# An attention kernel of two layers: GpSimd sums the exponentials of two query chunks, and projections change blocks

**Profiler page.** How to read it: one execution, slowest core, us unless ns; L and a number is a source line. 1 busy time by engine, 2 the same in 40 slices (tenths; PEclk the granted TensorE clock), 3 DMA queues, 4 the chain that set the end, 5 groups by cost and what they waited for, 6 DMA issues and landing times.

```text
span 644.0 us, 7098 instructions; the slowest of 8 cores (637.3 to 644.0 us)
## 1 busy us (share of the span) xinstructions
PE 588.7 (91%) x2510; PEld 455.6 (71%) x2510; DVE 514.5 (80%) x631; ACT 504.6 (78%) x696; POOL 237.0 (37%) x108
## 2 busy tenths in 40 slices
PE   4998999999999999988788967999899989999996
PEld 3786777777777777745467945777687867887885
DVE  3899999999999999997499866999567676666334
ACT  4986999999999999997475526778577868886553
POOL 0951555556565656552044454566100000000000
PEclk9999999999999999998897976999899999999999
DMA  8200000000000000072000000000100010002000
GB/s 239 76 1 1 0 1 1 2 0 1 0 2 0 1 0 2 0 193 69 0 1 2 0 1 0 1 1 0 18 17 33 1 42 8 0 2 49 2 0 34
DMA packets 5364, 12.86 MB, mean 20 GB/s; under 512 B 1232, under 2 KB 1488, under 8 KB 5328
## 3 DMA queue, kind: packets, MB, share of 16 engines
q1 hardware_dynamic: 5328, 12.40, 6.7%
HBM read 10.29 MB, written 2.11 MB: 19 GB/s over the span
## 4 chain that ended last, share of the span: by engine, by line
PE 40%; ACT 30%; DVE 17%; issue 10%; DMA 1%; POOL 0%; SPq 0%; DVEq 0%; ACTq 0%; POOLq 0%
PE ps L715 21%; ACT phi L863 13%; ACT xs L855 6%; ACT ring_values L855 5%; DVE plo L1315 5%; DVE unit_neg L1225 4%; PE ps L709 3%; PE ps L615 3%; PE ps L472 3%; ACT prob L855 3%; PE ps L561 2%; PE ps L522 2%; PE ps L541 2%; PE ps L668 2%; DVE first_neg L1219 1%
## 5 line engine op out<-in xcount | busy, mean ns | idle before, releaser
L1315 DVE TENSOR_TENSOR plo<-prob,phi 128x1024 fp32r<-128x1024 f32 x64 | 99.4, 1554 | 38.0 <-ACT prob L972 38.0
L541 PE MATMUL ps<-phi,v_low 128*128 128x512 f32 x256 | 108.4, 424 | 10.8 <-POOL plo L1042 7.6
L522 PE MATMUL ps<-ks,qs 128*128 128x512 f32 x256 | 102.5, 400 | 1.0 <-DVE v_low L1089 0.8
L541 PE MATMUL ps<-plo,v_low 128*128 128x512 f32 x256 | 101.5, 397 | 0.0
L522 PE MATMUL ps<-v_low,qs 128*128 128x512 f32 x256 | 100.7, 393 | 0.0
L965 ACT ACTIVATE phi<-ps 128x1024 fp32r<-128x1024 f32 x64 | 65.5, 1023 | 36.9 <-PE ps L709 36.9
L1225 DVE TENSOR_REDUCE unit_neg<-ps 128x1 f32<-128x1024 f32 x48 | 58.6, 1221 | 42.9 <-PE ps L615 42.9
L931 ACT ACTIVATE ps<-ps,unit_neg 128x1024 f32<-128x1024 f32 x48 | 52.2, 1088 | 37.4 <-DVE unit_neg L1225 37.4
L541 PEld LDWEIGHTS ps<-phi,v_low 128*128 128x128 f32 x256 | 48.7, 190 | 36.9 <-POOL plo L1042 18.4
L715 PE MATMUL ps<-phi,v_low 128*128 128x512 f32 x256 | 71.5, 404 | 2.8 <-DVE att L1373 1.5
L715 PE MATMUL ps<-phi,v_high 128*128 128x512 f32 x256 | 70.3, 400 | 0.0
(11 more groups left out here) (146 smaller groups left out, 1170.8 us busy)
## 6 DMA issues: line engine op xcount, KB each, us to landing
xs<-x_in SPq DMA_DIRECT2D x16, 512.0 KB, 5.7
y_out<-xs SPq DMA_DIRECT2D x8, 256.0 KB, 2.1
att<-z_dram SPq DMA_DIRECT2D x4, 256.0 KB, 4.2
att<-w_parts SPq DMA_DIRECT2D x1, 384.0 KB, 11.9
att<-w_parts SPq DMA_DIRECT2D x1, 256.0 KB, 4.3
wo0s<-w_o SPq DMA_DIRECT2D x1, 128.0 KB, 11.5
ident<-identity SPq DMA_DIRECT2D x1, 64.0 KB, 8.2
z_dram<-rzg SPq DMA_DIRECT2D x4, 2.0 KB, 1.4
```

The lines of the kernel that those rows point to most:

```text
L522: last = mm(dst[:, j, :], qs[:, t * P:(t + 1) * P], k0[:, cols(n)], start=k0 is ks, stop=k0 is k0lo)
L541: last = mm(ps[:, n % 2, :], v0[:, 2 * u + j, :], part[:, i % SLOTS, j * BANK:(j + 1) * BANK], start=u == 0 and j == 0 and part is phi, st ...
L1315: nc.vector.tensor_tensor(plo[:, u % SLOTS, :], prob[:, u % SLOTS, :], phi[:, u % SLOTS, :].bitcast(F32), ALU.subtract).then_inc(s1_lo, 1)
```

**Starting point.**

| what | value |
|---|---|
| median of 3 runs | 644.63 us (642.99 to 645.52) |
| profiled execution, its own time | 645.77 us |
| span of its slowest core (core 0), granted clock | 644.0 us, 0.972 |
| span of the other cores | 637.3 to 643.9 us |
| busy: PE, DVE, ACT, POOL | 588.7, 514.5, 504.6, 237.0 us |
| 300 to 305, 305 to 310, 310 to 320 us (end of layer one), granted clock | 0.66, 0.82, 0.92 |
| 376 to 382, 390 to 400, 456 to 464 us, granted clock | 0.82, 0.65, 0.85 |
| POOL's sums of the first chunk | 388.2 to about 453.8 us |
| one late step of PE (474.28 to 478.00 us) | 3.72 us |
| pair's maximum on DVE, pair's exponential on ACT, mean | 1221, 1088 ns |

**Computes.**

```python
def _L0(x, Wq, bq, Wk, bk, Wv, bv, Wo, bo, gamma):
    energy = jnp.einsum('bcn,bcm->bnm', q, k)
    att = softmax(energy.reshape(b, hw * hw)).reshape(b, hw, hw)   # over the whole matrix
    out = conv1x1(jnp.einsum('bcm,bmn->bcn', v, att), Wo, bo)
    return gamma[0] * out + x

def _L1(x, Wq, bq, Wk, bk, Wv, bv, gamma):
    energy = jnp.einsum('bdi,bdj->bij', q, k)
    attention = softmax(energy, axis=-1)                           # row by row
    out = jnp.einsum('bcj,bij->bci', v, attention)
    return gamma[0] * out + x
```

**Change tried.** GpSimd now sums the exponentials of chunks one and two; the pairs of chunk two are only reduced to maxima on DVE, and ACT's exponentials with sums are left to the pairs of chunks three and four. No pair is made ahead of step 0; steps 5 and 10 make two instead. DVE adds the two halves of each sum of GpSimd, PE sums it over the partitions. Chunks one and two are moved out of PSUM unscaled, and scaled and stored during chunk three. The rounded row maxima come from a second reduction in place of a copy. The rows of ones in `ks` are set by GpSimd near the end of layer one. In the tail of layer one, projections and ACT's moves change blocks. The diff, cut:

```diff
-WO_AT = {BLOCKS - 18: 0, BLOCKS - 13: 3, BLOCKS - 11: 4, BLOCKS - 9: 5, BLOCKS - 7: 6, BLOCKS - 5: 1, BLOCKS - 3: 2}
+ONES_AT = BLOCKS - AHEAD + 2
+WO_AT = {BLOCKS - 18: 0, BLOCKS - 13: 3, BLOCKS - 12: 4, BLOCKS - 8: 5, BLOCKS - 6: 6, BLOCKS - 4: 1, BLOCKS - 2: 2}
 WO_ORDER = list(WO_AT.values()) + [NC - 1]
 WO_BANK = {0: 2, 3: 4, 4: 6, 5: 4, 6: 6, 1: 4, 2: 6, NC - 1: 2}
-WO_MOVE_AT = {BLOCKS - 6: 3, BLOCKS - 4: 4, BLOCKS - 2: 5, BLOCKS - 1: 6}
+WO_MOVE_AT = {BLOCKS - 10: 3, BLOCKS - 8: 4, BLOCKS - 6: 5, BLOCKS - 4: 6}
...
-FIRST_SUM_AT = PAIRS + 1
-FIRST_OUT_AT = PAIRS + 6
-Z_ORDER = [1, 0, 2, 3]
+DOUBLE = (5, 10)
+def pairs_of(step):
+    if step >= ROWS_AT:
+        return [g for g in [step + LEAD] if g < QC * GROUP]
+    first = GROUP + step + len([d for d in DOUBLE if d < step])
+    return [first, first + 1] if step in DOUBLE else [first]
+SUMMED = 2
+SUM_AT = 1
+SCALED_AT = {2 * PAIRS + 3: (0, 0), 2 * PAIRS + 5: (0, 1), 2 * PAIRS + 8: (1, 0), 2 * PAIRS + 10: (1, 1)}
+Z_ORDER = [0, 2, 1, 3]
...
+def summed_at(step, after):
+    n, u = divmod(step, PAIRS)
+    return n - 1 if u == after and 1 <= n <= SUMMED else None
...
-        zacc = att[:, 0:WIDE]
+        def zacc(n):
+            return att[:, n * 3 * WIDE:(n * 3 + 1) * WIDE]
         zrow = att[:, 2 * WIDE:3 * WIDE].rearrange("p (s n) -> p s n", s=2)
-        raw = att[:, WIDE:2 * WIDE].rearrange("p (h n) -> p h n", h=CT)
+        def raw(n):
+            return att[:, (1 - n % 2) * WIDE:(2 - n % 2) * WIDE].rearrange("p (h n) -> p h n", h=CT)
...
-                    if n == NC - 1 and t == 1:
-                        pe.wait_ge(p1_vhi, NC - 1)
-                        if not values_on_pool(NC - 2):
-                            pe.wait_ge(*values_done(NC - 2))
-                        pair(GROUP, 6)
...
-            def step_pair(step):
-                g = step + LEAD
-                if g < QC * GROUP:
-                    pe.wait_ge(pair_free, g - GROUP)
-                    if step == FIRST_SUM_AT:
-                        pe.wait_ge(s1_sum, PAIRS)
-                        for q in range(TPC):
-                            for half in range(2):
-                                start = half * BANK + q * P
-                                last = mm(ps[:, 6, q:q + 1], zacc[:, start:start + P], ones[:],
-                                          start=half == 0, stop=half == 1)
-                        last.then_inc(first_sum, 1)
-                        pe.wait_ge(z_recip, z_count(0))
-                    pair(g, 6)
+            def step_pair(g):
+                if g == GROUP:
+                    pe.wait_ge(p1_vhi, NC)
+                elif g <= SUMMED * GROUP:
+                    pe.wait_ge(pair_max, g - GROUP)
+                else:
+                    pe.wait_ge(pair_free, g - SUMMED * GROUP)
+                pair(g, 6)
+            def sum_over_keys(n, bank):
+                pe.wait_ge(sum_halves, n + 1)
+                for q in range(TPC):
+                    last = mm(ps[:, bank, q:q + 1], zacc(n)[:, q * P:(q + 1) * P], ones[:], start=True, stop=True)
+                last.then_inc(sum_keys, 1)
...
+                        if summed_at(step, SUM_AT + 1) is not None:
+                            pe.wait_ge(z_recip, z_count(n - 1))
...
-            pe.wait_ge(pair_free, 1)
-            pair(GROUP + 1, 6)
...
-                if SLOTS <= step < PAIRS + SLOTS:
+                if SLOTS <= step < SUMMED * PAIRS + SLOTS:
...
-            sum_pair(GROUP + 1, 6)
             for n in range(QC):
                 final = n == QC - 1
                 for u in range(PAIRS):
...
                         exp1((u + 1) % PAIRS, n + (u + 1) // PAIRS)
                     if u == ROWS_AT and not final:
                         insert_rows(n + 1)
-                        share_z(n + 1)
-                    if step + LEAD < QC * GROUP:
-                        sum_pair(step + LEAD, 6)
+                        if n + 1 >= SUMMED:
+                            share_z(n + 1)
+                    for g in pairs_of(step):
+                        if g >= SUMMED * GROUP:
+                            sum_pair(g, 6)
...
+                if i == ONES_AT:
+                    pool.wait_ge(s0_energy, BLOCKS)
+                    pool.wait_ge(*hi_done(max(j for j in range(i) if hi_on(j) == ON_POOL)))
+                    pool.wait_ge(*lo_done(max(j for j in range(i) if lo_on_pool(j))))
+                    settled(pool)
+                    nc.gpsimd.memset(ks[K1:K1R, :].bitcast(F32), 1.0).then_inc(ones_set, 1)
+                    pool.wait_ge(ones_set, 1)
...
-            settled(pool)
-            nc.gpsimd.memset(ks[K1:K1R, :].bitcast(F32), 1.0).then_inc(ones_set, 1)
-            pool.wait_ge(ones_set, 1)
-            low_values1(NC - 2)
-            for u in range(PAIRS):
-                pool.wait_ge(s1_prob, u + 1)
+            for step in range(SUMMED * PAIRS):
+                n, u = divmod(step, PAIRS)
+                if step == SLOTS:
+                    low_values1(NC - 2)
+                pool.wait_ge(s1_prob, step + 1)
                 if u == 0:
                     settled(pool)
-                    nc.gpsimd.tensor_scalar(zacc, prob[:, 0, :], 1.0, 0.0, ALU.mult, ALU.add).then_inc(s1_sum, 1)
+                    nc.gpsimd.tensor_scalar(zacc(n), prob[:, 0, :], 1.0, 0.0, ALU.mult, ALU.add).then_inc(s1_sum, 1)
                     continue
-                pool.wait_ge(s1_sum, u)
-                nc.gpsimd.tensor_tensor(zacc, zacc, prob[:, u % SLOTS, :], ALU.add).then_inc(s1_sum, 1)
+                pool.wait_ge(s1_sum, step)
+                nc.gpsimd.tensor_tensor(zacc(n), zacc(n), prob[:, u % SLOTS, :], ALU.add).then_inc(s1_sum, 1)
...
+                nc.vector.tensor_reduce(neg_rows[:, :, 0], units, AX.X, ALU.min).then_inc(rows_hi, 1)
                 dve.wait_ge(rows_max, n + 1)
-                nc.vector.tensor_copy(neg_rows[:, :, 0], row_neg[:]).then_inc(rows_hi, 1)
...
+            def scale_late(n, k):
+                dve.wait_ge(z_in, 16 * (n + 1))
+                dve.wait_ge(y_scaled, n * CT + k + 1)
+                nc.vector.tensor_tensor(by_tile(raw(n)[:, k, :]), by_tile(raw(n)[:, k, :]), z_by_tile(n),
+                                        ALU.mult).then_inc(late_scaled, 1)
+                dve.wait_ge(late_scaled, n * CT + k + 1)
+                add_out(n, k)
...
+                    if summed_at(step, SUM_AT) is not None:
+                        dve.wait_ge(sum_keys, n)
+                        over_z(n - 1, ps[:, 2 * (u % 2), 0:TPC])
...
+                    if len(pairs) == 2:
+                        reduce_pair(pairs[1], 6)
+                    if u + 1 == PAIRS and SUMMED <= n + 1 < QC:
+                        sum_z(n + 1)
+                    if summed_at(step, SUM_AT - 1) is not None:
+                        dve.wait_ge(s1_sum, n * PAIRS)
+                        half = zacc(n - 1)
+                        nc.vector.tensor_tensor(half[:, 0:BANK], half[:, 0:BANK], half[:, BANK:2 * BANK],
+                                                ALU.add).then_inc(sum_halves, 1)
+                    if step in SCALED_AT:
+                        scale_late(*SCALED_AT[step])
...
+                    if n < SUMMED:
+                        nc.vector.tensor_copy(raw(n)[:, k, :], ps[:, 4 + k, :]).then_inc(y_scaled, 1)
+                    else:
+                        nc.vector.tensor_tensor(by_tile(raw(n)[:, k, :]), by_tile(ps[:, 4 + k, :]), z_by_tile(n),
+                                                ALU.mult).then_inc(y_scaled, 1)
...
-            reduce_pair(GROUP, 6)
             low1(0, 0)
-            reduce_pair(GROUP + 1, 6)
...
```

More of the change, by code:

```diff
@@ L253, in build @@
         rz = sb("rz", [P, TPC], F32)
-        rzg = sb("rzg", [P, 2, TPC], F32)
+        rzg = sb("rzg", [P, QC, TPC], F32)
         z_dram = nc.dram_tensor("z_dram", (QC, P, TPC), F32, kind="Internal").ap()
@@ L376, in build @@
         s1_first = sem("s1_first")
-        first_sum = sem("first_sum")
-        first_scaled = sem("first_scaled")
+        sum_halves = sem("sum_halves")
+        sum_keys = sem("sum_keys")
+        late_scaled = sem("late_scaled")
         s1_av = sem("s1_av")
@@ L438, in z_over @@
                 sp.wait_ge(z_scale, z_count(n))
-                sp.dma_start(z_dram[n], rzg[:, n % 2, :]).then_inc(z_out, 16)
-                sp.wait_ge(z_out, 16 * z_count(n))
+                sp.dma_start(z_dram[n], rzg[:, n, :]).then_inc(z_out, 16)
+                sp.wait_ge(z_out, 16 * (n + 1))
                 if n >= 2:
@@ L445, in z_over, with store @@
                              z_dram[n].rearrange("q t -> (q t)").partition_broadcast(P)).then_inc(z_in, 16)
[L447 to L451, removed]
+            def store(n):
                 for k in range(CT):
@@ L455, in _ @@
                     sp.dma_start(out[:, n, k, :], xs[:, n, k, :]).then_inc(out_stored, 16)
+            z_over(0)
+            z_over(1)
+            store(0)
+            z_over(2)
```

(69 more changed lines are left out.)

**Forecast.** It took DVE, busy without a gap while GpSimd sums, to bound steps at 3.88 us, against 3.72 where PE sets the pace. Terms: -5 - 8.5 - 2 - 1.3 + 2.5 + 2.4 + 1 = -10.9 us, about 634 us, range 628 to 641.5.

**Effect.** New time over old: 0.9721, so faster.

The kernel after takes 626.83 us (median of 4) against 644.63 us: the ratio to the kernel before is 0.9721, 95% interval 0.9685 to 0.9758, so it is 16 to 20 us faster. I forecast 634 us (628 to 641.5). The direction held, the size did not: about 18 us came instead of 10.9. In some executions one half of the chip had a lower clock: ratios leave these out (except that of run 4, where one of the four executions, 638.0 us, is counted; the others took 629.15 to 630.74 us), and the traces of runs 3, 4 and 5 are read on the six other cores, lines on core 0.

A forecast was written before the change was run, and what follows sets the result against it.

The forecast's parts named there:

- relieving ACT: Layer two: ACT, spared 16 exponentials, sets the pace nowhere, so that alone gives nothing.
- Chunk two: Layer two's second chunk: 2.5 us lost to slower steps, 1 us to half sums and reciprocals, 1.3 us gained from scaling.
- The start of layer two: Copy replaced, no pair made ahead: first energies at about 378.5 instead of 384.9 us, 8.5 us gained in all.
- the last chunks: Chunks three and four: no loss counted; chunk one's scaling spread over chunk three, where DVE has slack.
- Tail of layer one: End of layer one: earlier moves and later projections take away PE's waits of 5.8 us, of which 5 are kept.
- The two pairs inside chunk one: Two pairs from ahead of the loop now lie on DVE inside chunk one: 2.4 us lost.
- End of chunk one: PE's wait for a pair (1.62 us) and part of the low clock behind it go: 2 us gained.
- The contention: Chunk two: GpSimd's sums slow DVE's subtraction, so steps last 3.88 instead of 3.72 us: 2.5 us lost.
- the scaling: Chunk one's scaling, which stopped PE 1.3 us in chunk two, is spread over chunk three: 1.3 us gained.
- Half sums and reciprocals: Added work for the sums and reciprocals: 1 us lost.
- The way to the other side: GpSimd slows every DVE operation of chunk two, steps grow 0.8 us: 649 us; slower by over 0.5% had chance 0.04.

The follow-up runs named there:

- run 4: Kernel after, but rounded row maxima come from a copy again and GpSimd's last subtraction for the values stands ahead of the loop again: 630.0 us, ratio 0.9778.
- runs 3, 4 and 5: 3: kernel after, pairs 16 and 17 made ahead of step 0, 629.03 us; 4: 630.0 us; 5: as 3, GpSimd sums chunk one alone, 629.54 us.

**Why the prediction was right in its direction and wrong in its size.**

**What made the kernel faster.** Two places did. The first is the tail of layer one. With the moved projections alone the kernel before went from 646.21 to 637.31 us (ratio 0.9856), half of the gain and the largest part that one run isolates; in the full change 2.3 us of this are lost again to an early fill of the ones. ACT moved a finished projection out of its bank only after PE had come to need the bank; PE waited 2.39, 2.19 and 1.26 us, and on the slowest core ran at clocks of 0.66 to 0.92 meanwhile. The second is layer two: behind layer one's end the middle core takes 308.65 instead of 319.4 us. Of these 10.75 us, 2.75 go back when the rounded maxima are copied again and GpSimd's last subtraction stands ahead of the loop; 2.4 go back when the new order of the pairs and GpSimd's second chunk of sums are taken out together, and neither gives anything alone. The other 5.6 us remain. The traces put them at the ends of chunks one and two (2.0 and 1.9 us), at the scaling of chunk one (1.5) and at PE's sum over the partitions for chunk one (1.3), less 1.2 us lost in the last two chunks; no run isolates these.

**GpSimd's sums of chunk two, the change's headline, were never the main cause.** With sums of chunk one alone the kernel took 630.15 us, with the pairs' old order too 629.54, against 644.63 before and 626.83 after. The prediction said that relieving ACT gives nothing by itself, as ACT sets the pace nowhere. With the pairs made ahead that holds: 629.03 us with ACT relieved, 629.54 without. "Nowhere" was too strong: with two steps of two pairs each, PE waits 4.8 us for ACT unless it is relieved, and the kernel takes 630.15 instead of 626.83 us.

**Which steps failed.** Two terms of the sum were far off. Chunk two was counted as 2.2 us lost and gained 2.7, a difference of 4.9 us. The start of layer two was counted as 8.5 us and gave 12.5, a difference of 4.0 us. The steps with two pairs cost 2.1 us more than forecast, and the last chunks, counted as nothing, lost 1.6. The parts below are read on the slowest core of each trace, from 644.0 to 625.3 us.

**Tail of layer one: forecast 5 us, measured 5.7, by two errors that cancel.** The three waits were read rightly, and 5.8 us of them were cut to 5 "as ACT has its own work". The moves alone brought 7.6 us on the slowest core: 4.7 to 7.7 us where the clock had stayed full, 9.2 and 9.7 us on the two cores whose clock had fallen to 0.66. The prediction named this clock but left it out of the sum. Against this stood a cost that it left out altogether: the early fill of the ones on GpSimd (3.52 us) held a copy on DVE, 3.04 us instead of 0.69, PE waited 3.24 us behind it, and the clock was 0.80 for the next 10 us on the slowest core (1.00 on two others). With the fill alone put back behind the values of layer two, layer one ended at 312.65 instead of 315.0 us.

**Start of layer two: forecast 8.5 us, measured 12.5, from the row maxima to step 4 (12.2 on the middle core). The waits were the right ones; this term was sized too small.** The way to the first energies shrank by 6.8 us (8.6 to 1.8), near the 6.4 that the prediction has. What was too small is the part behind it: it kept 2 us for everything between step 0 and step 4, where the trace gives 5.3. Before, the second pair's wait of 3.33 us and matmuls at a clock of 0.50 to 0.65 both lay there; after, PE works densely from 373 us and the full clock is back at 376. A wait and the slow clock behind it were counted as one. Another 1.4 us, in no term of the forecast, came between layer one's end and the row maxima, where the slowest core before ran at 0.84 to 0.87 for 20 us; the middle core gained nothing there.

**The two pairs inside chunk one: forecast 2.4 us lost, measured 4.5 against the kernel before and 6.0 against the kernel after with both pairs made ahead.** DVE's time for two maxima was counted, PE's wait for the second one (2.06 us, behind a subtraction of 2.68) and the drop of the clock to 0.79 were not. One step lasted 7.61 instead of 3.73 us. What the pairs' new place won at the start, 8.2 us up to step 4, was mostly paid back here, 6.0 us up to step 16.

**End of chunk one: forecast 2 us, measured 2.5.** The wait of 1.62 us and its slow clock went.

**Chunk two: forecast 2.2 us lost on balance, measured 2.7 gained. The sign was wrong, and this is the largest error.** The contention was right: steps alternate between 3.74 and 4.02 us, 3.88 in the mean, and steps 20 to 31 lost 1.9 us by it. So was the scaling: step 25 lasts 4.01 instead of 5.27 us. Missed was that the chunk's own end had the same fault as that of chunk one: step 32 took 5.92 us before and 4.35 after. The prediction read the wait of 1.62 us at the first boundary and did not look whether it comes at the second, where the trace has the same 1.62 us. Half sums and reciprocals, counted as 1 us lost, gave time back: PE's sum over the partitions for chunk one takes eight matmuls in 0.95 us instead of sixteen in 1.84 and a wait of 0.27, and step 19 lasts 4.62 instead of 5.95 us. Steps 17 and 18 together changed by 0.1 us.

**Last chunks: forecast 0, measured 1.6 us lost.** Of these 0.75 us lie in one step of chunk four (5.36 instead of 4.60 us): DVE's four small operations for the denominators, 0.17 to 0.23 us each, now stand directly ahead of the copies out of PSUM that PE waits for (1.8 us), where before they had been done a step earlier. The sums for chunk two's denominators stand in chunk three now, and its steps 34 and 35 take 9.73 instead of 9.57 us. The rest is not explained.

**The way to the other side did not come.** It wanted every DVE operation slowed in chunk two. The pair's maximum took 1217 ns in the mean as before (1221): held by GpSimd were the subtraction, copies within SBUF and two small operations, and not the reductions.

The prediction also took the slowest core as typical. It stood 4.9 us above the middle core before and 1.6 us after; the middle core gained 15.4 us.

**What to carry to other kernels.**

Read each wait of the busiest engine together with the clock behind it, on more cores than one, and look for the same wait at every repetition of the structure: here moves placed three or four blocks too late cost 9 us in 645, and one wait of 1.62 us stood at two chunk ends. An operation moved off a path lands somewhere; before it is moved, look what DVE does beside it if it goes to GpSimd, and put no copy of DVE there, nor a small subtraction that others wait for. A headline change (relief of an engine) should be tested apart from the reordering that comes with it: here it gave nothing alone, and 16 of the 18 us came with neither it nor the pairs' new order.

**What the runs showed of the hardware.**

DVE copies within SBUF, even small ones, were held by a GpSimd operation that had begun: one of 128x4 took 2.32, 1.62 and 1.08 us instead of 0.17 and ended within 0.1 us of GpSimd's operation, one of 128x1024 took 3.04 instead of 0.69 us beside a fill of 2x4096 numbers, which only writes. A small subtraction with two inputs in SBUF (128x4) was held too, 1.16 instead of 0.16 us, and the product of 128x4 reciprocals with a factor, 1.08 instead of 0.23. Reductions with GpSimd at work kept their 0.17 and 1.21 us.

The Trainium skill, page "SBUF — State Buffer", section "Who interferes with whom", states that copies can take the port pair which DVE and GpSimd share, and that `tensor_reduce` on trn2 "never contends". The traces agree: at the end of chunk one, with GpSimd at work, the copy of the row maxima took 1.62 us, the second reduction that replaced it 0.16 us.

The clock behind a wait differs from core to core. With the same waits of 2 us at 300 to 310 us, cores 0 and 3 of the kernel before fell to 0.66 and the six others stayed at 1.00; that, and the low clock at 340 to 360 us (0.84 and 0.87 on core 0), set two of eight cores about 5 us behind the others. Where it fell, a wait cost more than its length: 2.06 us of waiting made a step 3.9 us longer, six matmuls behind it taking 2.76 instead of 1.56 us.
